# Starting expert slots while the second routing ends, with a first chunk of 16 tiles and six stages

## The chip, the cores and the metric

The kernel runs on one core of a Trainium2 chip. The metric is device time in microseconds (us), median of the runs.

## The reference, cut to what matters

x has 8192 tokens (128 graphs of 64 nodes) of 128 channels. A graph layer comes first and a mixture of experts follows.

```
x = x + gnn(layernorm(x), adj, ...)      # aggregate, linear 128->256, batchnorm, relu, linear 256->128, batchnorm
flat = layernorm(x)                      # 8192 rows of 128
probs = softmax(flat @ router_w.T)       # 8 experts
topk_probs, topk_idx = top_k(probs, 2)   # divided by their sum (+ 1e-09)
h = silu(flat @ w1[e].T) * (flat @ w3[e].T)      # 341 wide
x = x + sum over the token's two experts of gate * (h @ w2[e].T)
```

## The kernel before

Rows are held as 64 tiles of 128 tokens, in 16 groups of four tiles. After the second batchnorm of the graph layer, a loop over the 16 groups runs on four engines. ScalarE applies the batchnorm (`bn_apply`), TensorE transposes the group back to rows (`back_to_rows`), ScalarE copies it from PSUM (`gx_out`), GpSimd adds it to x (`residual`, L316), TensorE transposes the new rows (`x_cols`), ScalarE copies them (`xT_out`), and TensorE makes the router's logits. VectorE takes row statistics (`row_stats`, L603).

Routing is done in two chunks, of 20 and 44 tiles (`CHUNKS`). `route(c)` on VectorE selects each token's two experts (L626 to L636), TensorE counts them (`ranks`, L853 and L856), VectorE scans the counts (L654) and adds them to ranks, which gives every token its place in each expert's list (L658). ScalarE makes two exponentials (`exps`) for the gates. The end of `route` (L660 to L670) reduces places and gates and raises `routed`.

GpSimd then sends each tile's rows to their places in a list in DRAM, `list1`, with one indirect DMA for a tile (L326). The lists are worked on in slots of 128 rows of one expert. Phase 1 (71 slots, `FIRST`) serves each token's first expert and reads `list1`; its results are stored in `list2`, at the place of the second expert (L333). Phase 2 serves the second expert, in 71 slots more, and writes the output (L339). A slot's expert and row come from small tables (`etab`, `rtab`) that VectorE computes in four steps (`table`).

The slots of phase 1 are released in stages. A stage may begin once the tiles up to its entry of `STAGE_ENDS` are sent and its table is made; `DUE` says how many slots that allows: 13, 29 and 71. SyncE's queue (L248 to L256) waits for a stage's table and sends, loads its slots into a ring of 40, and goes on. In stage 1 it first issues `pads()`: a blank block behind the end of each of the eight lists, for `list1` and `list2`, 16 DMAs, which need the counts (`counted`, L725).

Within a slot g: ScalarE normalises the rows (`z_rows`, L450, two slots ahead), TensorE transposes them (L888), ScalarE takes the high half (L455) and VectorE the low half (L737), TensorE makes the products with w1 and w3 (L902), ScalarE the silu (L459), VectorE the gated product (L741), TensorE transposes and multiplies with w2 (L909, L917), VectorE adds into the rows (L747). Engines run their instructions in the order in which they are written. `between(g)` puts table steps on VectorE behind slot g's work. TensorE reads the experts of four slots at a time from `etab` (`fetch`), behind the products of a slot g with g % 4 == 2, for slots g+2 to g+5.

Of the kernel before, what the change touches and what calls it, by code (L numbers as in the profile page):

```python
# [4 lines left out]
P = 128  # L5
B, N, C = 128, 64, 128
TOK = B * N
T = TOK // P
# [13 lines left out]
CHUNKS = (20, 44)  # L22
STAGE_ENDS = (20, 36, 64)
# [22 lines left out]
def build(nc, x, adj, gw1, gw2, gvec, rw, w13, w2, out):  # L46
# [11 lines left out]
    with ExitStack() as ctx:  # L58
# [34 lines left out]
        d, dd, key, pf = (part(E * NTX) for _ in range(4))  # L93
# [12 lines left out]
        before = sb("before", [P, P])  # L106
# [25 lines left out]
        lane = sb("lane", [1, 7, E + 1])  # L132
# [8 lines left out]
        psL = [ps[:, b, :] for b in (5, 2)]  # L141
        psR = [6 * 512, 7 * 512 - E * CHUNKS[1]]
# [21 lines left out]
        bnout, outT_mm, gx_ev, x2_ok = sem("bnout"), sem("outT_mm"), sem("gx_ev"), sem("x2_ok")  # L164
# [3 lines left out]
        sel_ok, rank_mm = sem("sel_ok"), sem("rank_mm")  # L168
# [12 lines left out]
        def phase(g):  # L181

            return (0, FIRST) if g < FIRST else (FIRST, NI)


        @block.sync
        def _(sp):
# [79 lines left out]
        def _(gp):  # L267
# [44 lines left out]
            def residual(g):  # L312

                gp.wait_ge(gx_ev, g + 1)
                a = rows[:, g * GT:(g + 1) * GT, 0:C]
                gp.tensor_tensor(a, a, gx[:, g % 2, :].rearrange("p (t c) -> p t c", c=C), ALU.add).then_inc(x2_ok, 1)  # L316

            LATE = 3
            for g in range(GR - LATE):
                residual(g)  # L320
            for c, nt in enumerate(CHUNKS):
                gp.wait_ge(routed, c + 1)
                for t in range(chunk0[c], chunk0[c] + nt):
                    if t in (2, 4, 6):
                        residual(GR - LATE + t // 2 - 1)
# [19 lines left out]
        def _(act):  # L345
# [62 lines left out]
            def gx_out(g):  # L408
                act.wait_ge(outT_mm, g + 1)
                if g >= 2:  # L410
                    act.wait_ge(x2_ok, g - 1)
                S.activation(gx[:, g % 2, :], psT[g % 2], ACT.Copy).then_inc(gx_ev, 1)  # L412
# [13 lines left out]

            AHEAD = 4
            G0 = CHUNKS[0] // GT
            act.wait_ge(split, 2 * E)
            for g in range(AHEAD):  # L430
                bn_apply(g)
                if 1 <= g < 3:
                    gx_out(g - 1)
            for g in range(GR):
                xT_out(g)
                if g + 2 < GR:
# [45 lines left out]
        def _(dve):  # L482
# [111 lines left out]
            dve.wait_ge(consts, 11 + 2 * len(sizes))  # L594
            begin(V.tensor_copy(lane[:, 0, :], lanes))
# [3 lines left out]

            def row_stats(g):  # L600
                dve.wait_ge(x2_ok, g + 1)
# [4 lines left out]
            def sum_stats(c):  # L606
                g0, g1 = chunk0[c] // GT, (chunk0[c] + CHUNKS[c]) // GT
                for g in range(g0, g1):
                    ins = row_stats(g)
                ins.then_inc(stat_ok, 1)  # L610
                stats(1)
                ln_stats(slice(chunk0[c], chunk0[c] + CHUNKS[c]))

            def route(c):
                t0, nt = chunk0[c], CHUNKS[c]
                n, m = E * nt, E * (nt + 1)
# [13 lines left out]
                link(V.tensor_tensor(te(m1), over_t(rev), over_e(k1), ALU.is_equal))  # L630
# [5 lines left out]
                V.tensor_tensor(te(m2), over_t(rev), over_e(k1), ALU.is_equal).then_inc(sel_ok, 1)  # L636
# [16 lines left out]
                for k in range(TOPK):  # L653
# [4 lines left out]
                link(V.tensor_tensor(place[:, 0:2 * n].rearrange("p (k t e) -> p k t e", k=2, e=E), ranked,  # L658
                                     runs[:, :, :, 1:nt + 1].rearrange("p k e t -> p k t e"), ALU.add))
# [3 lines left out]
                with nc.allow_low_precision(reason="places are whole numbers below 2**24"):  # L663
                    begin(V.tensor_reduce(place1[:, tiles], te(spot), AX, ALU.add))
                    link(V.tensor_reduce(rows[:, tiles, PLACE].bitcast(i32),
                                         te(spot[:, n:2 * n]), AX, ALU.add))
                link(V.scalar_tensor_tensor(den, s, 1e-9, e2, ALU.mult, ALU.add))
                link(V.tensor_scalar(den, den, 1.0, None, ALU.add))
                link(V.reciprocal(rows[:, tiles, GATE], den))
                V.tensor_tensor(rows[:, tiles, GATE + 1], e2, rows[:, tiles, GATE], ALU.mult).then_inc(routed, 1)  # L670
                return runs
# [44 lines left out]
            sum_stats(0)  # L716
            runs = route(0)
            for step in range(STEPS):
                stage_table(step, 0, runs, CHUNKS[0])
            sum_stats(1)  # L720
            runs = route(1)
            for step in range(STEPS):
                stage_table(step, 1, runs, STAGE_ENDS[1] - CHUNKS[0])
            with nc.allow_low_precision(reason="places are whole numbers below 2**24"):
                V.tensor_copy(ctab[:, :].rearrange("p (k e) -> p k e", k=2),  # L725
                              runs[0:1, :, :, CHUNKS[1]]).then_inc(counted, 1)
# [254 lines left out]
```

## Time and profile before

| what | us |
|---|---|
| median of three runs (480.6 to 481.66) | 481.63 |
| the profiled execution's own time | 480.44 |
| its span | 478.6 |
| TensorE matmuls busy | 432.5 (90%) |
| VectorE busy | 291.8 (61%) |
| ScalarE busy | 275.3 (58%) |
| GpSimd busy | 279.9 (58%) |

TensorE is busy nine tenths of the span, in matmuls whose ends are modelled. The other engines are each busy some six tenths, and which of them holds the others depends on the stretch: the graph layers up to about 98 us, routing up to about 163 us, then phase 1 up to 314 us and phase 2 to the end.

### The profile page before, as it was taken

What the parts mean: (1) busy time and instruction counts of PE and PEld (TensorE: products, weight loads), DVE (VectorE), ACT (ScalarE), POOL (GpSimd) and SP (SyncE); (2) the same over time, 40 slices, a digit from 0 to 9 for tenths busy, and PEclk for the clock granted to TensorE, in tenths of its full rate; (3) what the DMA queues carried; (4) which work ended last, traced back from release to release, by engine and by line L of the source; (5) the groups of instructions that cost most, each with busy time, mean ns of one, the idle gap of its engine ahead of it and who ended that gap; (6) DMA issues with size and microseconds to landing.
All of it is one profiled execution on the core that took longest, in us unless ns stands there. A gap on an engine that the chain in (4) does not pass through costs nothing.

```text
span 478.6 us, 10148 instructions
## 1 busy us (share of the span) xinstructions
PE 432.5 (90%) x2891; PEld 384.2 (80%) x2891; DVE 291.8 (61%) x843; ACT 275.3 (58%) x659; POOL 279.9 (58%) x310
## 2 busy tenths in 40 slices
PE   0899989989781699999999999989999999999992
PEld 0666644478680499999999999979999999999992
DVE  5869648848789585558555555515555555555551
ACT  2588779179730376666666666505555555555551
POOL 3999753035587677777777774422445444454443
PEclk9999989999855699999999999999999999999998
DMA  7800242000011465315754221136763331010100
GB/s 211 247 9 1 83 124 74 0 1 1 11 38 57 106 190 124 94 59 159 194 161 136 96 93 57 69 78 193 208 190 109 86 102 35 29 35 31 32 31 17
DMA packets 38497, 42.74 MB, mean 89 GB/s; under 512 B 6895, under 2 KB 31518, under 8 KB 38448
## 3 DMA queue, kind: packets, MB, share of 16 engines
q1 hardware_dynamic: 30720, 24.92, 20.3%
q0 software_dynamic: 7728, 17.19, 10.4%
q8 instruction: 28, 0.46, 0.4%
q14 instruction: 21, 0.17, 0.1%
HBM read 23.08 MB, written 20.39 MB: 91 GB/s over the span
## 4 chain that ended last, share of the span: by engine, by line
PE 83%; DVE 7%; POOL 4%; ACT 2%; issue 2%; DMA 0%; POOLq 0%; SPq 0%; ACTq 0%; DVEq 0%
PE ps L902 27%; PE ps L917 19%; PE ps L909 9%; PE ps L787 6%; PE ps L808 5%; PE ps L792 4%; PE ps L888 3%; PE ps L779 3%; PE ps L842 2%; PE ps L834 2%; POOL list L326 1%; POOL rows L316 1%; PE ps L825 1%; PE ps L814 1%; POOL arena L300 1%
## 5 line engine op out<-in xcount | busy, mean ns | idle before, releaser
L741 DVE TENSOR_TENSOR big<-ps,big 128x341 f32<-128x341 f32 x142 | 72.9, 513 | 112.1 <-ACT big L459 111.9
L902 PE MATMUL ps<-w13s,zTh 128*128 x568 | 124.7, 341 | 0.0
L339 POOL DMA_INDIRECT out_rows<-big x71 | 69.7, 981 | 86.7 <-DVE big L747 80.6
L917 PE MATMUL ps<-w2s,hTs 114*128 (+1 forms) x852 | 118.5, 275 | 0.2
L459 ACT ACTIVATE big<-ps 128x341 f32<-128x341 f32 x142 | 64.5, 454 | 93.7 <-PE ps L902 93.0
L917 PEld LDWEIGHTS ps<-w2s,hTs 114*128 114x128 f32 (+1 forms) x852 | 106.2, 191 | 0.6 <-issue 0.6
L333 POOL DMA_INDIRECT list<-big x71 | 70.3, 990 | 31.5 <-DVE big L747 16.3
L902 PEld LDWEIGHTS ps<-w13s,zTh 128*128 128x128 f32 x568 | 88.3, 191 | 0.0
L326 POOL DMA_INDIRECT list<-rows,place x64 | 61.9, 968 | 23.8 <-issue 17.9
L909 PE MATMUL ps<-ident,big 128*114 128x128 f32 x426 | 69.8, 272 | 1.2 <-DVE big L741 0.7
L463 ACT ACTIVATE hTs<-ps 114x384 f32<-114x384 f32 x142 | 69.0, 486 | 2.4 <-PE ps L909 2.0
L902 PE MATMUL ps<-w13s,zTl 128*128 x284 | 67.7, 320 | 0.0
L909 PEld LDWEIGHTS ps<-ident,big 128*114 128x114 f32 x426 | 53.2, 134 | 5.5 <-DVE big L741 1.8
L455 ACT ACTIVATE zTh<-ps 128x128 fp32r<-128x128 f32 x142 | 39.3, 277 | 31.7 <-PE ps L888 31.7
L737 DVE TENSOR_TENSOR zTl<-ps,zTh 128x128 fp32r<-128x128 f32 x142 | 41.3, 291 | 22.0 <-ACT zTh L455 13.3
L747 DVE SCALAR_TENSOR_TENSOR big<-ps,big 128x128 f32<-128x128 f32 x142 | 49.8, 351 | 3.8 <-PE ps L917 3.8
L902 PEld LDWEIGHTS ps<-w13s,zTl 128*128 128x128 f32 x284 | 48.8, 188 | 0.0
L300 POOL TENSOR_SCALAR arena<-rows,mean,rstd 128x128 f32<-128x128 f32 x48 | 37.4, 791 | 8.3 <-DVE rows L560 8.3
L888 PE MATMUL ps<-ident,big 128*128 128x128 f32 x142 | 39.5, 278 | 1.7 <-DVE zTl L737 1.6
L450 ACT ACTIVATE big<-big 128x128 f32<-128x128 f32 x71 | 35.1, 494 | 8.9 <-DMA big<-list 8.9
L316 POOL TENSOR_TENSOR rows<-rows,st 128x512 f32<-128x512 f32 x16 | 18.9, 1184 | 30.0 <-ACT st L412 29.9
L792 PE MATMUL ps<-gw1s,ident 128*128 128x256 f32 x94 | 23.3, 409 | 7.5 <-DVE rows L670 7.0
(148 smaller groups left out, 506.3 us busy)
## 6 DMA issues: line engine op xcount, KB each, us to landing
big<-list SPq DMA_DIRECT2D x71, 131.0 KB, 2.2
big<-list SPq DMA_DIRECT2D x71, 67.0 KB, 2.4
st<-w_t SPq DMA_DIRECT2D x8, 341.0 KB, 6.2
list<-blank SPq DMA_DIRECT2D x9, 131.0 KB
list<-big POOLq DMA_INDIRECT x71, 2.7
out_rows<-big POOLq DMA_INDIRECT x71, 2.3
list<-rows,place POOLq DMA_INDIRECT x64, 2.3
w2s<-w_t SPq DMA_DIRECT2D x8, 114.0 KB
```

Of the source, the lines that this page charges most:

```text
L326: gp.indirect_dma_start(list1, bass.IndirectOffsetOnAxis(place1[:, t:t + 1], 0), rows[:, t, :], None).then_inc(sent[sum(t >= n for n in ST ...
L333: gp.indirect_dma_start(list2, bass.IndirectOffsetOnAxis(ring[:, i, PLACE:PLACE + 1].bitcast(i32), 0), ring[:, i, :], None, bounds_check=E ...
L339: gp.indirect_dma_start(out, bass.IndirectOffsetOnAxis(ring[:, i, HOME:HOME + 1].bitcast(i32), 0), ring[:, i, 0:C], None, bounds_check=TOK ...
L459: S.activation(sil[:, g % 2, :], ps13[g % 2][:, 0:HF], ACT.Silu).then_inc(silu_ok, 1)
L463: S.activation(hTs[:, g % 2, :], psh, ACT.Copy).then_inc(hT_ok, 1)
L741: V.tensor_tensor(hsl[:, g % 2, 0:HF], ps13[g % 2][:, HF:2 * HF], sil[:, g % 2, :], ALU.mult).then_inc(h_ok, 1)
L747: V.scalar_tensor_tensor(ring[:, i, 0:C], psy[g % 2], ring[:, i, gate:gate + 1], ring[:, i, 0:C], ALU.mult, ALU.add).then_inc(y_ev, 1)
L792: mm(ps[:, bank, 0:HID], ident[:, :], gw1s[:, :], start=True, stop=True)
L888: nc.tensor.transpose(psz, ring[:, i, ROW1:ROW2], ident[:, :]).then_inc(zT_mm, 1)
L902: ins = mm(o, z[:, b, :], w13_at(e, part, c0, n), start=st, stop=sp_)
L909: ins = nc.tensor.transpose(psh[:, j * P:(j + 1) * P], hsl[:, g % 2, j * KC:(j + 1) * KC], ident[:, :])
L917: ins = mm(psy[g % 2], hTs[0:k, g % 2, j * P:(j + 1) * P], w2_at(e, j, k), start=(j == 0), stop=(j == 2))
```

## The change

It does the following.

- The first chunk has 16 tiles, the second 48. There are six stages, which allow 9, 13, 19, 27, 39 and 71 slots.
- The first chunk's selection keeps three of its intermediate arrays in PSUM (`sel0`) and not in SBUF. Two comparisons take `key` in place of the constant `rev` (L630 and L636 of before).
- The sums of x and the graph layer's output are made by VectorE, straight from PSUM, for the groups 0 to 3 and 12 to 15 (`sums`); GpSimd and ScalarE keep groups 4 to 11. GpSimd's sends no longer have sums between them.
- `route` ends with the places and raises `placed`. TensorE waits for `placed` of the second chunk in place of `routed`. The rest, `route_end`, runs directly for the first chunk, and for the second one behind slots 0 and 1, with the copy of the counts.
- The tables of stages 1 to 5 are made between slots, in steps behind the slots 2, 6, 10, 16 and 24 and the three slots after each; the table of phase 2 is made behind slots 32 to 35.
- ScalarE gets small activations (`table_of`) that load the tables of Exp, Sqrt and Silu at places written out; the first root and exponentials come one group earlier.
- In SyncE's queue `pads()` stands ahead of the wait for stage 1's table.

```diff
-CHUNKS = (20, 44)
-STAGE_ENDS = (20, 36, 64)
+CHUNKS = (16, 48)
+STAGE_ENDS = (16, 20, 26, 34, 46, 64)
...
+        n0 = E * CHUNKS[0]
+        sel0 = [ps[:, 5, (k + 1) * n0:(k + 2) * n0] for k in range(3)]
...
             for s in range(STAGES):
-                sp.wait_ge(tabled, s + 1)
                 if s == 1:
                     pads()
+                sp.wait_ge(tabled, s + 1)
...
+        SUM0, SUM1 = 4, 12
...
-                if g == G0 + 2:
+                if g == G0 + 1:
                     root(slice(0, CHUNKS[0]))
+                    table_of(ACT.Exp, 0)
                 if g == G0 + 5:
                     exps(0)
+                    table_of(ACT.Sqrt, 1)
             root(slice(CHUNKS[0], T))
+            table_of(ACT.Exp, 2)
             exps(1)
+            table_of(ACT.Silu, 3)
...
+            def sums(g):
+                dve.wait_ge(outT_mm, g + 1)
+                a = rows[:, g * GT:(g + 1) * GT, 0:C]
+                V.tensor_tensor(a, psT[g % 2].rearrange("p (t c) -> p t c", c=C), a, ALU.add).then_inc(x2_dve, 1)
...
+            def route_end(c, step):
...
+                if step == 1:
+                    all_done()
+                    link(V.scalar_tensor_tensor(den, s, 1e-9, e2, ALU.mult, ALU.add))
+                    link(V.tensor_scalar(den, den, 1.0, None, ALU.add))
+                    link(V.reciprocal(rows[:, tiles, GATE], den))
+                    V.tensor_tensor(rows[:, tiles, GATE + 1], e2, rows[:, tiles, GATE], ALU.mult).then_inc(routed, 1)
+                    return
+                dve.wait_ge(placed, c + 1)
                 link(V.tensor_tensor(spot[:, 0:2 * n], place[:, 0:2 * n], pair[:, 0:2 * n], ALU.mult))
                 dve.wait_ge(ex_out, 2 * c + 2)
                 begin(V.tensor_reduce(s, te(dd), AX, ALU.add))
...
+            sums(0)
+            for g in range(1, G0):
+                sums(g)
+                row_stats(g - 1)
...
+            STEPS = 4
+            STAGE_AT = (2, 6, 10, 16, 24)
 
             def between(g):
 
-                if 2 <= g < 2 + STEPS:
-                    stage_table(g - 2, 2, runs, CHUNKS[1])
-                elif 24 <= g < 24 + STEPS:
-                    table(g - 24, FIRST, FIRST, runs[0:1, 1, :, CHUNKS[1]], lane[:, 6, :], True)
+                if g < 2:
+                    route_end(1, g)
+                if g == 1:
+                    with nc.allow_low_precision(reason="places are whole numbers below 2**24"):
+                        V.tensor_copy(ctab[:, :].rearrange("p (k e) -> p k e", k=2),
+                                      runs[0:1, :, :, CHUNKS[1]]).then_inc(counted, 1)
+                for k, g0 in enumerate(STAGE_AT):
+                    if g0 <= g < g0 + STEPS:
+                        a, b = DUE[k], DUE[k + 1]
+                        table(g - g0, a, b - a, runs[0:1, 0, :, STAGE_ENDS[k + 1] - CHUNKS[0]], lane[:, 0, :],
+                              k + 1 == STAGES - 1)
+                if 32 <= g < 32 + STEPS:
+                    table(g - 32, FIRST, FIRST, runs[0:1, 1, :, CHUNKS[1]], lane[:, 6, :], True)
...
-            pe.wait_ge(routed, len(CHUNKS))
+            pe.wait_ge(placed, len(CHUNKS))
```

VectorE, from the second chunk's places (`ps,ran`) into the first slots. Before, the whole end of the routing and four table steps stand ahead of slot 0 (the last rows of the routing are shown, `ctab` is the counts):

```order
L658 TENSOR_TENSOR arena<-ps,ran 128x704 [waits dseq]
L660 TENSOR_TENSOR arena<-arena 128x704 [waits dseq]
L662 TENSOR_REDUCE sm<-arena 128x44 [waits ex_out,dseq]
L664 TENSOR_REDUCE place<-arena 128x44
L665 TENSOR_REDUCE rows<-arena 128x44
...
L725 CAST ctab<-ran 1x16
L737 TENSOR_TENSOR zTl<-ps,zTh 128x128 [waits zh_ok] x2
```

With the change the low halves of slots 0 and 1 (`zTl`) and slot 0's gated product (`big<-ps,big`) follow the places directly:

```order
L677 TENSOR_TENSOR arena<-ps,ran 128x768 [waits dseq]
L796 TENSOR_TENSOR zTl<-ps,zTh 128x128 [waits zh_ok] x2
L800 TENSOR_TENSOR big<-ps,big 128x341 [waits silu_ok]
L696 TENSOR_TENSOR arena<-arena 128x768 [waits placed]
L698 TENSOR_REDUCE sm<-arena 128x48 [waits ex_out,dseq]
L700 TENSOR_REDUCE place<-arena 128x48
L701 TENSOR_REDUCE rows<-arena 128x48
L796 TENSOR_TENSOR zTl<-ps,zTh 128x128 [waits zh_ok]
L800 TENSOR_TENSOR big<-ps,big 128x341 [waits silu_ok]
...
L692 RECIPROCAL rows<-sm 128x48 [waits dseq]
L693 TENSOR_TENSOR rows<-sm,rows 128x48 [waits dseq]
L784 CAST ctab<-ran 1x16
```

The end of the routing and the counts moved behind the gated products of slots 0 and 1.

SyncE's queue around the padding writes, before. `rtab` rows are register loads for up to four slots, `big<-list1` is the load of a slot, and `ctab` is the register load for the eight padding writes behind it. 13 slots are loaded ahead of this place:

```order
L218 TENSOR_LOAD rtab
L244 ISA
L244 DMA big<-list1 128x134
L218 TENSOR_LOAD ctab [waits counted,tabled]
L228 ISA
L228 DMA list1<-blank 128x134
...
L218 TENSOR_LOAD ctab
L228 ISA
L228 DMA list2<-blank 128x262
...
L218 TENSOR_LOAD rtab [waits sent1]
```

With the change 9 slots are loaded ahead of it:

```order
L239 TENSOR_LOAD rtab
L265 ISA
L265 DMA big<-list1 128x134
L239 TENSOR_LOAD ctab [waits counted]
L249 ISA
L249 DMA list1<-blank 128x134
...
L239 TENSOR_LOAD ctab
L249 ISA
L249 DMA list2<-blank 128x262
...
L239 TENSOR_LOAD rtab [waits sent1,tabled]
```

The writes stand four slots further forward in the queue, and the loads of slots 9 and later stand behind them.

## Rows read from the trace of the kernel before

**Rows 1.** the page: the chain that ended last, shares by engine
```profile
PE 83%; DVE 7%; POOL 4%; ACT 2%; issue 2%; DMA 0%; POOLq 0%; SPq 0%; ACTq 0%; DVEq 0%
```

**Rows 2.** the chain that ended last, in order of time: start, duration, what
```profile
70.40 24.03 PE ps L808 x56
...
165.21 1.28 ACT L459
...
226.99 0.94 PE ps L902 x6
...
305.18 0.94 PE ps L902 x6
```

**Rows 3.** timeline of TensorE: start us, us, what, idle before
```profile
65.01 5.40 PE L814 MATMUL ps<-big,gw2s 128*128 128x512 f32 x8 [1.75 <-ACT big L399]
...
159.00 4.63 PE L792 MATMUL ps<-gw1s,ident 128*128 128x256 f32 x10 [7.03 <-DVE rows L670]
...
163.43 0.42 PE L888 MATMUL ps<-ident,big 128*128 128x128 f32 x1
...
176.24 0.88 PE L902 MATMUL ps<-w13s,zTh 128*128 x4
...
180.70 0.90 PE L902 MATMUL ps<-w13s,zTh 128*128 x4
```

**Rows 4.** timeline of VectorE, between the two graph layers and the slots
```profile
89.44 0.75 DVE L583 TENSOR_SCALAR big<-ps,vec 128x512 f32 x1
...
114.05 1.10 DVE L630 TENSOR_TENSOR arena<-num,sm 128x160 bf16<-128x160 f32 x1
...
126.47 0.32 DVE L662 TENSOR_REDUCE sm<-arena 128x20 f32<-128x160 f32 x1 [2.41 <-ACT sm L425]
...
130.46 1.75 DVE L701 TENSOR_SCALAR etab<-arena 1x13 int32<-1x13 f32 x1
...
132.78 8.38 DVE L603 BATCH_NORM_STATS2 st<-rows 128x6 f32<-128x128 f32 x43
...
143.85 0.52 DVE L626 TENSOR_REDUCE sm<-ps 128x44 f32<-128x352 f32 x1 [1.46 <-PE ps L842]
...
154.02 1.39 DVE L658 TENSOR_TENSOR arena<-ps,ran 128x704 f32<-128x704 f32 x1
...
161.83 0.16 DVE L725 CAST ctab<-ran 1x16 int32<-1x16 f32 x1
```

**Rows 5.** timeline of ScalarE: routing, then one slot
```profile
121.38 0.81 ACT L406 ACTIVATE big<-big,bnsh,bnsc 128x512 f32<-128x512 f32 x1
...
180.59 0.49 ACT L450 ACTIVATE big<-big 128x128 f32<-128x128 f32 x1
...
180.98 0.28 ACT L455 ACTIVATE zTh<-ps 128x128 fp32r<-128x128 f32 x1
```

**Rows 6.** timeline of SyncE's queue: DMAs issued, merged
```profile
159.44 8.01 SPq L244 DMA_DIRECT2D big<-list  x13
...
168.25 10.11 SPq L228 DMA_DIRECT2D list<-blank  x16
```

**Rows 7.** SyncE's register loads (L218), and the landing of slot loads (L244)
```profile
L218 SPq TENSOR_LOAD <-rtab x37: 292/876/1262, 158.7 to 387.7; - x37
...
DMA to landing us min/median/max: 2.0/2.4/4.0
```

**Rows 8.** timeline of VectorE: the last step of a table between slots
```profile
176.41 0.35 DVE L747 SCALAR_TENSOR_TENSOR big<-ps,big 128x128 f32<-128x128 f32 x1
...
178.18 0.06 DVE L707 MEMSET lane<- 1x1 f32 x1
```

**Rows 9.** timeline of GpSimd: second chunk's first row send, phase 1's last
```profile
159.22 0.95 POOL L326 DMA_INDIRECT list<-rows,place  x1 [1.99 <-DVE rows L670]
...
315.38 0.99 POOL L333 DMA_INDIRECT list<-big  x1 [0.30 <-issue]
```

**Rows 10.** busy time by window; after POOL comes PE's granted clock
```profile
66.00:68.00 2.00, 2.00 (x3) 0.67 (x2) 0.00 (x0) 2.00 (x4) 0.99 (x1) 0.50 0.60 202
```

More of the change, by code:

```diff
@@ L91, in part @@
             return arena[:, used[0] - n:used[0]]
-        d, dd, key, pf = (part(E * NTX) for _ in range(4))
+        selx = [part(E * NTX) for _ in range(3)]
+        dd = part(E * NTX)
         place, spot = (part(TOPK * E * NTX) for _ in range(2))
@@ L183, in phase, with on_pool, summed, rows_read @@
             return (0, FIRST) if g < FIRST else (FIRST, NI)
+        SUM0, SUM1 = 4, 12
+        def on_pool(g):
+            return SUM0 <= g < SUM1
+        def summed(g):
+            if on_pool(g):
+                return x2_pool, g - SUM0 + 1
+            return x2_dve, g + 1 if g < SUM0 else g + 1 - (SUM1 - SUM0)
+        def rows_read(g):
+            return (gx_ev, g - SUM0 + 1) if on_pool(g) else summed(g)
         @block.sync
@@ L311, in _ @@
             gp.wait_ge(consts, 11 + 2 * len(sizes))
-            def residual(g):
-                gp.wait_ge(gx_ev, g + 1)
+            for g in range(SUM0, SUM1):
+                gp.wait_ge(gx_ev, g - SUM0 + 1)
                 a = rows[:, g * GT:(g + 1) * GT, 0:C]
[L316 to L320, printed above, removed]
+                gp.tensor_tensor(a, a, gx[:, g % 2, :].rearrange("p (t c) -> p t c", c=C), ALU.add).then_inc(x2_pool, 1)
             for c, nt in enumerate(CHUNKS):
@@ L604, in row_stats @@
                 return ins
[L606 to L612, printed above, removed]
             def route(c):
                 t0, nt = chunk0[c], CHUNKS[c]
+                d, key, pf = sel0 if c == 0 else selx
                 n, m = E * nt, E * (nt + 1)
@@ L664, in route @@
                     begin(V.tensor_reduce(place1[:, tiles], te(spot), AX, ALU.add))
[L665 to L671, printed above, removed]
+                    begin(V.tensor_reduce(rows[:, tiles, PLACE].bitcast(i32),
+                                          te(spot[:, n:2 * n]), AX, ALU.add))
             def table(step, n0, n, ends, done, partly):
@@ new lines, in _ @@
+            runs = route(0)
+            route_end(0, 0)
+            route_end(0, 1)
+            first = runs[0:1, 0, :, CHUNKS[0]]
+            late = range(SUM1, GR)
+            for k, g in enumerate(late):
+                sums(g)
+                if k < 2:
+                    table(2 * k, 0, DUE[0], first, lane[:, 0, :], False)
+                    table(2 * k + 1, 0, DUE[0], first, lane[:, 0, :], False)
+                else:
+                    row_stats(G0 + 2 * k - 4)
+                    row_stats(G0 + 2 * k - 3)
@@ new lines, in _ @@
+            for g in range(G0 + 4, GR):
+                ins = row_stats(g)
+            ins.then_inc(stat_ok, 1)
+            stats(1)
+            ln_stats(slice(CHUNKS[0], T))
+            runs = route(1)
+            STEPS = 4
+            STAGE_AT = (2, 6, 10, 16, 24)
+            def between(g):
+                if g < 2:
[11 more added lines that the diff above has]
+                    table(g - 32, FIRST, FIRST, runs[0:1, 1, :, CHUNKS[1]], lane[:, 6, :], True)
@@ L829, in x_cols @@
             def x_cols(g):
-                pe.wait_ge(x2_ok, g + 1)
+                pe.wait_ge(*summed(g))
                 if g >= 2:
```

56 lines of the change are left out of this document (29 added, 27 removed).

## The prediction

> **What bounds the kernel now.** I read the chain that ended last first. By engine it is 83% TensorE [rows 1]. The chain in order of time shows the two slot phases as one unbroken TensorE loop: from 226.99 to 305.18 there are 38 slots, so a slot costs 2.058 us, and nothing else in that stretch matters [rows 2]. So the 142 slots cost what they cost, and the change can only move three things: when the first slot starts, whether the loop is interrupted, and the seam between the phases. Next, the timeline of TensorE: it idles 7.03 us until the second routing ends, warms up for 4.43 us and transposes slot 0 at 163.43 [rows 3]. VectorE before it is a nearly closed chain: the first routing ends 1.75 us after its exponentials at 126.47, then the first table, the row statistics, and the second routing from 143.85 [rows 4]. Last, the queues that feed slots: SyncE loads 13 slots from 159.44, then issues the 16 padding writes from 168.25 to 178.36 [rows 6]; GpSimd sends the rows of the second chunk from 159.22 and stores the last slot of phase 1 at 315.38 [rows 9]. Below, "product g" is the first matmul of slot g (L902): product 6 begins at 176.24, product 8 at 180.70 [rows 3].
>
> **The front, from 98 us to slot 0.** The first four sums go from two steps (ScalarE, GpSimd) to one VectorE operation. The nearest row for it is 0.75 for 128x512 out of PSUM [rows 4]. That saves one hop of about 1 us. The first exponentials move one group of four tiles forward; the activation behind which they now stand ended at 122.2 [rows 5]. It comes 1.0 earlier by the hop, and about 1.1 later because the exponential's table load (1.28, as the one at 165.21 [rows 2]) now sits in a ScalarE that is nearly full. So they end at 122.7, where VectorE took them up at 126.47 [rows 4]: 3.8 us gained. From there to 132.78 VectorE needed 6.3 us for the end of the first routing and the table; of those about 1.6 were one blocked operation, 1.75 long at 130.46 [rows 4], and GpSimd has no sum to do at that time any more: 4.7. Then four sums (3.0), 48 tiles of statistics at 8.38/43 each (9.4) and the scaling (1.3): the second selection begins at 141.1. Logits don't hold it, so the 1.46 of waiting at 143.85 goes too [rows 4]. Eleven selection operations of 0.52 and a gap of 0.04, for 48 tiles in place of 44, are 6.6; ranks, scans and places, 5.5 in the trace (149.9 to the end of the 1.39 at 154.02 [rows 4]), become 6.0. TensorE is released at 153.7 in place of 159.00, **5.3 us earlier**, and slot 0 stands at 158.1.
>
> That selection works out of PSUM takes away waits such as the 1.10 at 114.05, among neighbours of 0.32 [rows 4]. I give it no term, because the first routing then waits for the exponentials, as now for 2.41 [rows 4]. The Trainium skill (SBUF — State Buffer, SBUF: two separate sides) says that VectorE with two SBUF inputs and a GpSimd operation that reads SBUF lock each other out for a whole instruction; by it each such wait would be up to a GpSimd sum. By the rows the gain is covered, by the rule alone one would count some 3 us.
>
> **The first slots.** What left the front is not gone: spot, three reductions, the gate chain and the counts (158.95 − 155.41 = 3.5, here 3.7 for 48 tiles) now stand in VectorE's queue between slots 0, 1 and 2. Behind them waits the low half of z for slot 2, and TensorE for that. Of the first part (2.4) 1.9 shows; the second (1.3) ends just when TensorE would ask. The silu's table, loaded in advance, gives back 0.6 of its 1.28 [rows 2], since the first products end only then. Product 6 comes at 172.8, against 176.24: **3.4 ahead**. Up to here the change is a gain.
>
> **The padding writes.** They need the counts, which VectorE now copies after slot 1's gated product: slot 0 at 158.1, its product gated at 161.6, 2.4 of routing, 0.9 for slots 2 and 1, 1.3 of routing: 166.2. Now 9 slots are loaded ahead of the writes, before it was 13; behind them in the same queue stands slot 9. So: 166.2, plus 0.8 (the gap from 167.45 to 168.25) plus 10.1 for 16 writes [rows 6], plus a register load of 0.9 and a landing of 2.4 [rows 7]: slot 9's rows are there at 180.5. ScalarE stands in order: it normalises the rows of slot g+2 ahead of the high half of slot g+1 (180.59, then 180.98 [rows 5]), so product 8 begins 1.1 to 1.2 after the landing, at 181.7. By the beat it would begin at 176.9. **TensorE idles 4.8 us**, and product 8 is **1.0 later than before** (180.70). Mark that the earlier start of the slots can't help this: the counts move with the slots.
>
> **Tables that are just in time.** A table's last step starts behind slot g's VectorE work and ended at 178.24 [rows 8], 2.0 after product 6, so 4.06 after product 5; with 6 or 8 slots in it and not 42 I take 3.7. In the third stage (slots 13 to 18) that is step 9: SyncE loads slot 13 at 3.7 + 0.9, it lands at 7.0 after product 9, and ScalarE would want it at 4.0. Less the 1.1 that ScalarE stands ahead, **2.0 lost**. In the fourth (slots 19 to 26) the rows come in time, but TensorE fetches the experts of slots 16 to 19 together, with a register load of about 0.9 behind the table: 4.6, against 3.3 at which it would go on: **1.2 lost**. In the second stage the same wait lies under the padding stall. The later tables have five and more slots of room; steps for them that fill VectorE's slack add perhaps **0.2**. The Trainium skill (DMA: Bandwidth & Descriptors, Latency and other measured facts) puts a register load at no less than about 0.6 us; the trace's median is 0.876. By the page's figure each of the two losses would be 0.3 smaller.
>
> **The clock.** TensorE ran at half its rate (0.50, 1.2 GHz) at 66 to 68 us [rows 10], after 1.75 us of idling [rows 3]: 8 matmuls took 5.40, where 56 at full rate took 24.03 [rows 2], so 2.0 were lost. At slot 0 the clock is low too, warm-up or not. An idle of 4.8 in the midst of slots I expect to cost the same, **2.2** with the transposes around it. Bounds: 0 if it stays at 2.4 GHz, 4.5 if it falls again at the third stage.
>
> **The seam.** GpSimd's sends start 7 us later (166.4 against 159.22) and are 48, not 44. At 1.265 and 1.29 apiece (a row's length and its gap of 0.30 [rows 9]) they take 60.7, and 70 stores 90.3: the last store can start at 317.4, against 315.38. With slots that end 6.7 later it has caught up by then, and costs nothing.
>
> **Sum.** 1.0 + 2.0 + 1.2 + 0.2 + 2.2 = 6.6, on the profiled execution's own time of 480.44 (its span of 478.6 and 1.8 around it): 487.0. The median of the runs, 481.63, lies 1.2 above that execution; I say **487.5**.
>
> **Rivals.**
> - *The stall comes, the clock stays up.* For it: the shorter gaps in the slots leave it at 2.4 GHz, and TensorE was full for 18 us before. Against: [rows 10]. 480.4 + 4.4, with the runs' offset 485.3. Chance 0.22.
> - *The clock falls twice*, again at the waits of the third stage: 489.5 to 492. Chance 0.14.
> - *Not slower: the feed holds.* The mechanism is SyncE's queue: if the padding writes took 5 us and not 10.1, slot 9 would land in time, and the loop would run 3.4 ahead. What decides is whether the landing comes before 175.6. Then tables still cost 3.2, and GpSimd's last store at 317.4, its landing (2.3) and the load (2.4) let phase 2 begin at 322.1, where the trace has it begin at 321.8. So even then nothing is won: 480 to 482. Faster than that needs the tables early too and the counts by 163: about 478. For it speaks only that my times of the front are sums of many terms; against it that 16 writes took 10.11. Chance 0.17, 0.06 of it faster.
> - The likeliest, as summed, 486 to 489: 0.47. Its own range is 485.8 to 489.
>
> **Numbers.** A change of 0.3% (1.4 us) is about what can be told from none. The front's sum may be off by 1.5 either way, and that moves everything one to one; the clock's bounds are the widest. The range of 481.8 to 490.5 leaves out most of the second fall and of the case in which the feed holds. Slower 0.83, same 0.11, faster 0.06.
>
> **What would show it.** TensorE released near 153.7 and slot 0 near 158; the 16 writes from 167, slot 9 landing near 180.5, a TensorE gap of 4 to 5 us before product 8, followed by a granted clock of 0.5; then gaps near slots 12 and 14. I am wrong if the writes end before 172, if VectorE's routing ends before slot 1, or if the seam opens later than the slots alone would have it.

## The result, and the profile after

The changed kernel takes **493.88 us** in the median of four runs (493.43 to 497.31), the kernel before 481.64 beside it. The ratio is 1.0288, 95% interval 1.026 to 1.0316: slower by 12.2 us, where I had forecast 487.5, in a range of 481.8 to 490.5. A later batch gave the same code 491.27 us in six runs from 486.29 to 495.8, while the kernel before stayed within 479.79 to 482.04. That spread is a finding of its own. All ratios leave out runs that took over 1.5% longer than the fastest of the same kernel, medians and ranges don't, so that a ratio need not be the quotient of two medians, and one kernel below, with two such runs of four, has none.

The chain that ended last, shares by engine, of the changed kernel (before: [rows 1]):

```profile
PE 79%; DVE 9%; ACT 2%; SPq 2%; issue 2%; DMA 2%; POOL 1%; POOLq 0%; ACTq 0%; DVEq 0%
```

SyncE's queue and a DMA, at 0% before, have 2% each: the padding stall. But the larger loss is ahead of it. TensorE's timeline of the changed kernel, the lines that answer to [rows 3]:

```profile
114.98 1.06 PE L901 MATMUL ps<-rwc,aggT 128*128 128x8 f32 x8 [0.88 <-ACT aggT L432]
...
117.74 1.71 PE L901 MATMUL ps<-rwc,aggT 128*128 128x8 f32 x8
119.30 1.09 PE L884 MATMUL ps<-ident,big 128*128 128x128 f32 x4
...
158.88 4.63 PE L851 MATMUL ps<-gw1s,ident 128*128 128x256 f32 x10 [3.69 <-DVE arena L677]
163.31 0.42 PE L947 MATMUL ps<-ident,big 128*128 128x128 f32 x1
...
178.60 0.87 PE L961 MATMUL ps<-w13s,zTh 128*128 x4
...
181.90 0.87 PE L961 MATMUL ps<-w13s,zTh 128*128 x4
...
188.72 0.48 PE L947 MATMUL ps<-ident,big 128*128 128x128 f32 x1 [4.63 <-DVE zTl L796]
188.85 1.49 PE L961 MATMUL ps<-w13s,zTh 128*128 x4
```

TensorE is released for its warm-up at 158.88, as before (159.00), not at 153.7. Between two lines of the same eight logit matmuls (L901) the duration goes from 1.06 to 1.71. The windows say why (the changed kernel; after POOL comes PE's granted clock):

```profile
116.00:118.00 2.00, 2.00 (x15) 1.82 (x15) 0.84 (x4) 1.88 (x5) 1.43 (x2) 0.72 0.00 0
118.00:144.00 26.00, 25.45 (x123) 25.35 (x123) 15.58 (x72) 10.20 (x18) 15.51 (x16) 0.50 0.10 33
...
180.00:188.00 8.00, 3.24 (x25) 3.05 (x25) 1.56 (x8) 1.08 (x3) 6.17 (x7) 1.00 0.97 196
188.00:190.00 2.00, 1.28 (x5) 1.28 (x6) 1.54 (x7) 1.61 (x6) 1.39 (x3) 0.64 0.11 36
190.00:192.00 2.00, 2.00 (x11) 1.93 (x10) 0.58 (x2) 0.88 (x3) 1.67 (x2) 0.51 0.24 73
192.00:194.00 2.00, 2.00 (x17) 1.98 (x17) 0.85 (x5) 1.16 (x5) 1.42 (x2) 1.00 0.21 71
```

The clock fell from 2.4 to 1.2 GHz near 117 us and stayed there for the rest of the group loop, though the profile has TensorE busy for 25.45 of the next 26 us. A group of four tiles then takes 3.30 us (six from 116.91 to 136.72); at full rate it takes 1.7 to 2.1 (117.37, 119.11, 121.22 in the other execution of the same code, below).

The kernel before has the same fall, ten us later. A line of its TensorE, then two of its windows:

```profile
126.91 1.81 PE L842 MATMUL ps<-rwc,aggT 128*128 128x8 f32 x8 [1.02 <-ACT aggT L418]
```

```profile
126.00:128.00 2.00, 1.09 (x6) 1.10 (x6) 1.41 (x6) 2.00 (x6) 0.00 (x0) 0.75 0.00 0
...
132.00:140.00 8.00, 6.72 (x31) 6.23 (x32) 7.92 (x43) 1.79 (x3) 6.85 (x8) 0.50 0.12 36
```

In both kernels TensorE has just idled behind a table load of ScalarE, for 1.02 us before and for 0.88 us here. The change loads the exponentials' table at 112.95 us and no longer at 124.63, and so brings such a gap forward to a place with half of the groups still to come.

VectorE's timeline of the changed kernel, answering to [rows 4]:

```profile
117.13 0.24 DVE L670 COPY ps<-num 128x8 f32<-128x8 f32 x2 [2.73 <-PE ps L915]
...
125.44 0.28 DVE L698 TENSOR_REDUCE sm<-arena 128x16 f32<-128x128 f32 x1 [6.20 <-ACT sm L439]
...
130.35 0.69 DVE L624 TENSOR_TENSOR rows<-ps,rows 128x512 f32<-128x512 f32 x1 [1.56 <-PE ps L884]
...
137.57 7.80 DVE L629 BATCH_NORM_STATS2 st<-rows 128x6 f32<-128x128 f32 x40
...
146.55 0.55 DVE L645 TENSOR_REDUCE sm<-ps 128x48 f32<-128x384 f32 x1
...
157.38 1.45 DVE L677 TENSOR_TENSOR arena<-ps,ran 128x768 f32<-128x768 f32 x1
164.08 0.29 DVE L796 TENSOR_TENSOR zTl<-ps,zTh 128x128 fp32r<-128x128 f32 x1 [5.25 <-ACT zTh L475]
```

ScalarE waits for TensorE's transposes ahead of them (1.86 and 1.52), so the first exponentials end at 125.34 (I had 122.7). Each of the last sums waits for TensorE's transposes too (1.56, and twice 1.0 more), and the second selection begins at 146.55 in place of 141.1. The last line is a thing I had not looked for: VectorE stands idle for 5.25 us while TensorE warms up.

SyncE's queue in the changed kernel, and from the chain the landing of slot 9, answering to [rows 6]:

```profile
149.97 5.18 SPq L265 DMA_DIRECT2D big<-list  x9
172.99 9.10 SPq L249 DMA_DIRECT2D list<-blank  x16
...
182.19 1.32 SPq L239
...
183.69 3.97 DMA big<-list
```

Slot 9's load is issued at 183.69 and lands 3.97 later. That is the greater part of the stall ahead of product 8, with the half clock after it in the windows above.

### The profile page after: what moved, and what is told of

Read it like the earlier page. It is cut to its first block, busy times and chain, and to the rows that moved or that the text cites. A ratio compares the mean times of both kernels' runs of the same rounds, so it can differ in the third digit from the quotient of the medians.

```text
span 491.8 us, 10188 instructions
## 1 busy us (share of the span) xinstructions
PE 440.9 (90%) x2891; PEld 394.3 (80%) x2891; DVE 294.3 (60%) x899; ACT 272.1 (55%) x655; POOL 270.5 (55%) x302
## 4 chain that ended last, share of the span: by engine, by line
PE 79%; DVE 9%; ACT 2%; SPq 2%; issue 2%; DMA 2%; POOL 1%; POOLq 0%; ACTq 0%; DVEq 0%
PE ps L961 25%; PE ps L976 17%; PE ps L968 9%; PE ps L846 6%; PE ps L867 5%; PE ps L851 4%; PE ps L947 3%; PE ps L838 3%; PE ps L901 3%; PE ps L884 2%; DVE st L629 2%; PE ps L893 1%; SPq L249 1%; DMA big<-list 1%; PE ps L873 1%
## 5 line engine op out<-in xcount | busy, mean ns | idle before, releaser
L961 PE MATMUL ps<-w13s,zTh 128*128 x568 | 126.4, 345 | 0.0
L961 PEld LDWEIGHTS ps<-w13s,zTh 128*128 128x128 f32 x568 | 89.7, 194 | 0.1
L846 PE MATMUL ps<-aggT,gw1s 128*128 128x512 f32 x64 | 30.0, 593 | 0.0
L838 PEld LDWEIGHTS ps<-ahat,arena 128*128 128x128 f32 x128 | 18.2, 208 | 14.4 <-issue 12.3
```

Source lines behind the costliest of these rows:

```text
L846: mm(psH[b][:, h, :], gw1s[:, h * P:(h + 1) * P], aggT[:, b, :], start=True, stop=True).then_inc(hid_mm, 1)
L961: ins = mm(o, z[:, b, :], w13_at(e, part, c0, n), start=st, stop=sp_)
```

## Experiments

Eleven kernels in three batches, each batch beside the kernel before on its own chip; "release" is the first matmul of the warm-up. A filling is one or two matmuls whose result nobody reads, put where TensorE would idle.

| kernel | median us (lowest to highest, runs) | ratio, interval |
|---|---|---|
| no loop tables | 488.97 (486.2–494.64, 5) | 1.0113, 1.008–1.0146 |
| filling | 486.42 (485.87–491.89, 4) | 1.0153, 1.0089–1.0218 |
| padding late | 492.12 (489.67–494.12, 4) | 1.0235, 1.0185–1.0284 |
| five stages | 490.49 (489.12–492.54, 4) | 1.0203, 1.0161–1.0244 |
| ends in the warm-up | 481.93 (478.1–486.79, 4) | none |
| ends, tables early | 477.9 (473.66–482.9, 10) | 0.9942, 0.9904–0.9979 |
| the same, one filling | 474.25 (473.14–479.78, 5) | 0.9887, 0.9847–0.9927 |
| before, released at the places | 479.08 (477.25–480.8, 10) | 0.9989, 0.9964–1.0015 |
| the change again | 491.27 (486.29–495.8, 6) | 1.0204, 1.0169–1.0238 |
| the change, three fillings | 487.31 (485.54–487.94, 5) | 1.0117, 1.0093–1.0141 |
| ends, tables early, three fillings | **474.84** (474.05–475.26, 5) | **0.9866, 0.9844–0.9888** |

The kernel before had medians of 480.64, 479.71 and 481.46 in the three batches (kernels 1 to 4, 5 to 8, 9 to 11). Its executions spread over 1.9, 4.7 and 2.3 us there, so numbers of two batches are compared with care.

### The front and the clock

**No loop tables.**

```diff
                     root(slice(0, CHUNKS[0]))
-                    table_of(ACT.Exp, 0)
...
                     exps(0)
-                    table_of(ACT.Sqrt, 1)
```

> The changed kernel without the two small activations that load ScalarE's tables of Exp and Sqrt inside the loop over groups; the Exp table is then loaded just ahead of the first exponentials, at group 9. Theory C (the clock: the 1.28 us table load at 112.95 leaves TensorE idle for 0.88 us at 114.1, its granted clock falls to 0.5 at 117 and stays there to the end of the loop, so each group takes 3.31 us and not 1.96): the clock stays at 1.0 until about 124 us, five to six groups more run at full rate, TensorE is released from the second routing near 154 to 156 and not at 158.88, and the kernel takes 489 to 491. Rival D (the new front is slow of itself: the ranks one group earlier, the VectorE sums, the waits for GpSimd's first sums at 107.8 and 111.7): the clock falls at 117 all the same, release at 158 to 160, time 493 to 495.

The table load went to 121.01 us, ahead of the exponentials themselves; TensorE's gap went with it, and the clock fell behind the gap in its new place. TensorE's timeline, then its windows, of this kernel:

```profile
123.25 1.56 PE L899 MATMUL ps<-rwc,aggT 128*128 128x8 f32 x8 [0.99 <-ACT aggT L432]
124.66 1.09 PE L882 MATMUL ps<-ident,big 128*128 128x128 f32 x4
```

```profile
122.00:124.00 2.00, 1.01 (x8) 0.77 (x7) 1.08 (x6) 1.99 (x6) 0.00 (x0) 0.91 0.00 0
124.00:144.00 20.00, 14.89 (x72) 14.79 (x72) 17.36 (x81) 6.49 (x10) 14.71 (x16) 0.50 0.15 48
```

Release at 154.34, product 8 at 182.79. The clock held 6 us longer than in the changed kernel, so some three more groups ran at full rate, where the expectation had five or six.

**Filling.** Two matmuls that nobody reads, in the 0.88 us that TensorE idled on the table load.

```diff
                 x_cols(g)
+                if g == CHUNKS[0] // GT + 3:
+                    warm(6, 2)
                 if g > 0:
                     logits(g - 1)
```

> The changed kernel with two more warming matmuls (four rows of 0.22 us, output not used) on TensorE ahead of the logits for which it idled at 114.1: work added, nothing taken away. Theory C: if the idle time lets the clock fall, filling it holds the clock at 1.0 past 117, and the kernel is faster though it does more: release near 153 to 156, time 488 to 491. Rival D: the fill costs nothing or up to 0.9 us, release at 158.9 to 160, time 494 to 495.

Its timeline of TensorE, and a window:

```profile
113.98 1.03 PE L851 MATMUL ps<-gw1s,ident 128*128 128x256 f32 x4
115.02 1.06 PE L901 MATMUL ps<-rwc,aggT 128*128 128x8 f32 x8
...
153.39 2.93 PE L851 MATMUL ps<-gw1s,ident 128*128 128x256 f32 x6 [3.69 <-DVE arena L677]
```

```profile
118.00:124.00 6.00, 4.95 (x44) 4.46 (x43) 2.77 (x11) 5.46 (x11) 2.82 (x3) 1.00 0.01 3
```

Work was *added* to TensorE, and the profiled execution is 7.7 us shorter in span (484.1 against 491.8), with the release at 153.39 where I had predicted 153.7. The padding late and the five stages of the same batch (below) keep the gap, and their clock fell behind it, at about 119 and 117 us. This reads like proof that the gap makes the clock fall. The next batch showed that it isn't that simple: two kernels with this same 0.88 us gap, unfilled (ends in the warm-up; ends, tables early), kept 1.00 past it in their profiled executions. So I ran the change itself again.

**The change again.** No edit.

> The changed kernel once more, nothing edited, on the chip of the two runs beside it. In its four executions so far the mean granted clock was 0.927 to 0.936, and the profiled one lost 1.35 us in each of some twenty groups after TensorE's clock fell at about 117 us; yet two kernels with the same instructions up to there kept 1.00 past it in their profiled executions. Theory L (the fall at 117 us is a matter of chance from one execution to the next): most executions are at 493 to 497 us with a mean clock of 0.93, some lie 4 to 8 us lower with a clock of 0.94 to 0.95, and the range of the executions is over 5 us. Theory S (this instruction stream always falls there, and the other two differed by something later in the program): all executions lie within 492 to 498 us.

Theory L in kind: the executions spread over 9.5 us, 486.29 to 495.8, though only two of six lie at 493 or above, not most. (Of the "some twenty groups" of the expectation the timeline has about eight behind 117 us.) The profiled execution was the fastest, and it is the prediction's own case. Its TensorE (timeline), SyncE (timeline), and two windows:

```profile
115.44 1.06 PE L901 MATMUL ps<-rwc,aggT 128*128 128x8 f32 x8 [0.88 <-ACT aggT L432]
...
153.64 4.59 PE L851 MATMUL ps<-gw1s,ident 128*128 128x256 f32 x10 [3.69 <-DVE arena L677]
...
182.10 1.49 PE L961 MATMUL ps<-w13s,zTh 128*128 x4
```

```profile
166.71 9.00 SPq L249 DMA_DIRECT2D list<-blank  x16
177.32 22.91 SPq L265 DMA_DIRECT2D big<-list  x11
```

```profile
118.00:122.00 4.00, 3.77 (x35) 3.54 (x35) 1.65 (x4) 3.50 (x7) 2.37 (x3) 1.00 0.00 0
126.00:128.00 2.00, 2.00 (x19) 2.00 (x17) 1.64 (x8) 1.11 (x2) 1.56 (x2) 0.83 0.20 69
```

The same gap of 0.88 us, and the clock stayed at 2.4 GHz until about 127. One code, two executions: 158.88 and 153.64 at the release, 493.57 and 486.29 us in all.

**Three fillings**, in the change and in the kernel with ends and tables early (below):

```diff
+                if g in (4, 6):
+                    warm(6, 1)
                 x_cols(g)
+                if g == CHUNKS[0] // GT + 3:
+                    warm(6, 2)
```

> The changed kernel with work of no use on TensorE ahead of three of its waits in the group loop: one matmul ahead of the transposes of the groups 4 and 6 (idle 0.36 and 0.23 us on GpSimd's sums), two ahead of the logits of group 6 (idle 0.88 us on ScalarE's table load). Each takes about 0.5 us, so some 0.8 us is added that no wait covers. The kernel with the last of these three alone took 486.4 us against 493.9. Theory G (each idle gap ahead gives the clock an occasion to fall): with all three gone the clock falls more rarely before 126 us than with one gone, median 484 to 487 us, few executions above 489. Theory L (the fall hits at random whatever the gaps are): the executions scatter as those with one gap filled or with none do, 485 to 495 us, and the median is not below the 493.9 us of the changed kernel by more than 3 us.

> The kernel with the second selection's ends and counts in TensorE's warm-up and the five later tables built up at the slots 0, 4, 8, 16 and 24, now with all three fillings of the group loop. With one filling it took 473.1 to 479.8 us, median 474.3, and its slowest execution was one in which the clock fell at about 109 us, ahead of the filling and behind the two gaps on GpSimd's sums. Theory G: those two filled, no such execution comes, all of them lie at 473 to 476 us, ratio to the kernel before 0.985 to 0.990. Theory L: it scatters over 473 to 483 us as before, with a ratio of 0.987 to 0.997.

Theory G fits both better, with the first median 0.3 above its range. The clean pair is the changed kernel with and without the fillings, in one batch on one chip: all five executions within 2.4 us against six over 9.5 (6.8 without the longest), and ratios of 1.0117 and 1.0204 whose intervals don't meet. For the other kernel the five with fillings lie within 1.2 us and the ten without within 9.2 (473.66 to 482.9), but those ten ran on the chip on which the kernel before spread over 4.7 us as well, so part of the narrowing can be the chip's. With one filling, two of nine executions stood apart (491.89, 479.78). The second of them was profiled: the clock fell behind a gap of 0.37 us on GpSimd's sums, ahead of the filling, and came back behind the filling. Lines of TensorE's timeline and windows of that kernel (ends, tables early, one filling):

```profile
107.20 0.66 PE L892 MATMUL ps<-ident,rows 128*128 128x128 f32 x4 [0.37 <-POOL rows L336]
...
116.48 1.91 PE L850 MATMUL ps<-gw1s,ident 128*128 128x256 f32 x4
```

```profile
108.00:110.00 2.00, 2.00 (x16) 2.00 (x16) 1.18 (x4) 1.39 (x4) 0.80 (x2) 0.73 0.00 0
110.00:118.00 8.00, 8.00 (x37) 7.73 (x36) 3.35 (x14) 6.10 (x11) 3.48 (x3) 0.50 0.00 0
118.00:120.00 2.00, 2.00 (x15) 1.90 (x15) 0.00 (x0) 0.00 (x0) 0.00 (x0) 0.71 0.00 0
```

The last line matters for the reading. From 110 to 118 us TensorE had no gap at all and stayed at 1.2 GHz; the filling (L850) ran from 116.48, closed no gap there, and near 119 the clock was back at 2.4 GHz. In the three profiles in which the clock fell near 117 to 119 with nothing filled it did not come back before the loop's end. So a filling may help by the matmuls that it adds as much as by the gap that it closes. A kernel with the same matmuls away from the gaps would tell the two apart; none was run.

### The padding writes

**Padding late:** `pads()` at stage 3 and not at stage 1.

```diff
-                if s == 1:
+                if s == 3:
                     pads()
```

> The changed kernel with the 16 padding writes issued after the loads of the first three stages (19 slots) and not of the first (9). Theory P (the writes ahead of slot 9's load in SyncE's queue cost the TensorE gap of 5 us before product 8, and the clock that falls in it costs 1.4 more): product 8 comes at 184.5 to 186 in place of 188.85, held only by the table of stage 1 that is just in time, with no product at half rate; time 489 to 490. Rival (slot 9 waits for its rows to be sent, or for its table, whatever the writes do): product 8 stays within 1 us of 188.85, and the time at 493 to 494.5.

SyncE's timeline and ScalarE's line at slot 9's landing, of this kernel:

```profile
197.11 9.79 SPq L249 DMA_DIRECT2D list<-blank  x16
```

```profile
185.07 0.49 ACT L470 ACTIVATE big<-big 128x128 f32<-128x128 f32 x1 [2.25 <-DMA big<-list]
```

Product 8 comes 3.36 after product 7, not 6.95, and there is no half clock behind it (1.00 in the window 188 to 190). The writes themselves cost what they did, 9.79 us; but slot 9's rows now wait for stage 1's table, and product 8 is still 1.3 late, and slot 19 stands behind the writes (product 18 comes 4.49 after product 17), which the expectation of 489 to 490 had left out. The time of 492.12 misses it: the ratio of 1.0235 is not told from the change's 1.0288, as their intervals overlap.

**Ends in the warm-up.** The whole of `route_end(1)` and the copy of the counts go into VectorE's 5.25 idle us.

```diff
             runs = route(1)
+            route_end(1, 0)
+            route_end(1, 1)
+            with nc.allow_low_precision(reason="places are whole numbers below 2**24"):
+                V.tensor_copy(ctab[:, :].rearrange("p (k e) -> p k e", k=2),
+                              runs[0:1, :, :, CHUNKS[1]]).then_inc(counted, 1)
...
-                if g < 2:
-                    route_end(1, g)
-                if g == 1:
-                    with nc.allow_low_precision(reason="places are whole numbers below 2**24"):
-                        V.tensor_copy(ctab[:, :].rearrange("p (k e) -> p k e", k=2),
-                                      runs[0:1, :, :, CHUNKS[1]]).then_inc(counted, 1)
```

> The changed kernel with one move on VectorE: the end of the second routing and the copy of the counts stand directly behind the release of TensorE (where VectorE idled for 5.25 us while TensorE warmed up), not behind slots 0 and 1. Theory P (padding writes wait for the counts, slot 9 for the padding writes): the writes run from 164 to 173, slot 9 no longer waits for them but only for its table, product 2 comes 1.9 us earlier, product 8 at 183 in place of 188.85, no product at half rate; time 486 to 487.5. Rival (slot 9 waits for its table or its rows, and the order in the queue only hides that): product 8 at 187 or later, time 491 to 493.

VectorE's timeline of this kernel, first and last line of what moved, and SyncE's:

```profile
153.25 0.96 DVE L696 TENSOR_TENSOR arena<-arena 128x768 f32<-128x768 f32 x1
...
156.87 0.15 DVE L777 CAST ctab<-ran 1x16 int32<-1x16 f32 x1
158.18 0.29 DVE L795 TENSOR_TENSOR zTl<-ps,zTh 128x128 fp32r<-128x128 f32 x1 [1.15 <-ACT zTh L475]
```

```profile
158.18 9.52 SPq L249 DMA_DIRECT2D list<-blank  x16
```

VectorE is done before slot 0 needs it, the writes run from 158.18, and products 2 to 6 follow each other at 2.06. Product 8 comes at 175.64, 17.0 behind product 0, where the change's execution with the same clock in the group loop (the one of 486.29) has 23.0. The expectation had product 8 at 183, since it started from the execution in which the clock had fallen early. What is left are the waits for tables, of 1.1 and 0.8 us at products 7 and 8, and those at 11, 12 and 15: so of the stall ahead of product 8, 1.9 us is not the writes' but the table's, and stays without them.

### The tables that are just in time

**Five stages**, which allow 9, 16, 27, 41 and 71 slots: slots 9 to 15 come with one table, slots 16 to 26 with the next.

```diff
-STAGE_ENDS = (16, 20, 26, 34, 46, 64)
-STAGE_AT = (2, 6, 10, 16, 24)
+STAGE_ENDS = (16, 23, 34, 48, 64)
+STAGE_AT = (2, 8, 16, 28)
```

> The changed kernel with five stages, up to 9, 16, 27, 41 and 71 slots (tiles 16, 23, 34, 48, 64), and table steps from slots 2, 8, 16 and 28 on: every table but the first is done two slots or more ahead of its use. Theory T (the tables just in time cost 2.2 us at products 11 and 12 and 1.0 at product 15): those gaps go, time 490.3 to 491. Rival (the gaps are the register loads' own or those of the sends, and go elsewhere): time 493 to 494.5.

From product 9 the products follow each other at 2.06: 192.77, 194.82, 196.88, 198.94, up to 205.12 for product 15, 12.35 us for six; in the changed kernel 192.34 to 207.95, 15.61. So the just-in-time tables cost 3.3 behind product 9.

**Ends and tables early:** the edit above, and the tables of stages 1 to 5 behind the slots 0, 4, 8, 16, 24.

> As the run before it, and the table steps of the first three stages two slots earlier (from slots 0, 4 and 8 on, six stages kept). Theory T (tables that are just in time): no gap at products 7 to 9, 11, 12 or 15; product 8 at 180.8, 2 us earlier than in the run before it, and 3.2 more further on: time 481 to 483. Rival (the gaps come from the sends, or from GpSimd at the seam): 484 to 486.

Every product from product 2 (161.33) on comes about 2.06 after the one before, so the causes in the slots are out. This kernel is faster than the changed one, and than the kernel before by 0.6% (0.2 to 1.0). **With one filling**:

> As the run before it, and two warming matmuls more on TensorE at group 7, which hold its clock over the table load. Theory C: the release comes at 153.5 and all that follows 5.4 us earlier: 475.5 to 478. Rival S (GpSimd's 48 sends and 71 stores, 151 us from the end of the routing on, bind the seam once the slots are earlier): the last store at 308 to 309 does not bind by its own count, so this rival gives 481 only if the sends start later than 160.

It takes 474.25 us, less than expected, in spite of the execution at 479.78 whose windows are shown above.

### Is the early release worth anything by itself?

**Before, released at the places:** the kernel before, with TensorE waiting for the places of the second routing and not for its end.

```diff
-            pe.wait_ge(routed, len(CHUNKS))
+            pe.wait_ge(placed, len(CHUNKS))
```

> The kernel before, with one part of the change: TensorE waits for the second chunk's places, not for the end of its routing (release of VectorE 3.5 us earlier). Theory R (there the first chunk's 20 sends, which share GpSimd with three sums and land at about 159, hold TensorE just as long): the warm-up starts at 158.5 to 159.2 in place of 159.00, and the time is within 0.5 us of the kernel before. Rival (VectorE alone holds it): warm-up at 155.5, slot 0 about 2.2 us earlier, time 479 to 479.5 where the kernel before has 481.6.

TensorE's timeline of this kernel:

```profile
157.78 4.60 PE L793 MATMUL ps<-gw1s,ident 128*128 128x256 f32 x10 [6.78 <-DMA list<-rows,place]
```

The landing of the first chunk's rows releases it, and no longer VectorE. It starts 1.2 us earlier than in [rows 3], but VectorE's end of the routing, for which it waited before, comes 1.0 earlier in this execution as well (157.96 against 158.95), so the early release itself gains some 0.2. With 20 tiles in that chunk it buys nothing that can be measured.

## Why the prediction was wrong, by its steps

| step | predicted | the change, profiled at 493.57 | the change again, at 486.29 |
|---|---|---|---|
| first exponentials end | 122.7 | 125.34 | 122.63 |
| second selection begins | 141.1 | 146.55 | 141.32 |
| TensorE released | 153.7 | 158.88 | 153.64 |
| counts copied | 166.2 | 171.66 | 165.39 |
| 16 writes, start and length | 167.0, 10.1 | 172.99, 9.10 | 166.71, 9.00 |
| slot 9 lands | 180.5 | 187.66 | 180.92 |
| product 8 | 181.7 | 188.85 | 182.10 |
| its own time | 487.0 | 493.57 | 486.29 |

**The failed step is the front's term**, "TensorE is released at 153.7 in place of 159.00, 5.3 us earlier": in the first profiled execution it is 0.1. The sentence in it that is wrong is "Logits don't hold it". Every duration in that sum was of a TensorE at 2.4 GHz or of VectorE. The trace of the kernel before already had the clock at 1.2 GHz from 127 us on, behind a gap on a table load; the sum priced the earlier table load on ScalarE alone (1.1) and put what it does to TensorE at nothing. At 1.2 GHz TensorE sets the pace of the loop. It holds ScalarE, so the exponentials end 2.7 later than in the other execution, and the sums (1.56, 1.03 and 1.07 of waiting), which with the statistics behind them lose 2.5 more: 5.2 at the release. What VectorE and ScalarE did there was priced well: eleven operations of the first selection out of PSUM, of 0.29 or 0.30 and none blocked, a sum 0.69 where I had 0.75; that the first selection's gain vanishes in waits is there too (2.73 and 6.20 behind it). The point of the fall differs between two executions of one code, about 117 and about 127 us. The Trainium skill (TensorE: Matmul & The Clock Gate, What's actually happening) says that the number of matmuls that one and the same kernel runs before its clock first rises differs from run to run. What it states of the rise is here true of the fall. So a single number for the front was wrong in form too: of ten executions it fits two (486.29 and 488.21), if one goes by their times. Of the rivals, the second fall of the clock, at the third stage, gave 489.5 to 492; there was a further fall, but in a stretch for which I had none.

**The first slots:** right in kind and up to 1.2 short. Routing's first part stands in VectorE's queue, and 1.56 and 2.02 of it show at product 2 in the two executions (predicted 1.9). Product 6 is 15.3 and 15.9 behind slot 0's transpose, where I had 14.7. The terms named in the prediction give less still: 12.8 as before, 1.9 more and 0.6 back are 14.1, product 6 at 172.2 and not at 172.8. The forecast of the time doesn't use that number.

**The padding writes:** right in kind and in the sum's 1.0 for product 8 (1.4 in the execution whose front came as predicted). From product 6 to product 8 it takes 10.25 and 8.13 us, where two slots at the beat take 4.12: a stall of 6.1 and 4.0, predicted 4.8. Some 2 us of it lies with stage 1's table: the kernel with the ends in the warm-up keeps 1.9. The first execution's is longer because its first products ran at half rate (1.48 against 0.89) and held the counts up by 1.0. Of the pieces, the writes are 1.0 shorter, the register load is 1.32 and not 0.9, and the landing is 3.97 and not 2.4. In the stretch from 180 to 188 the DMA engines were 97% busy, and GpSimd sent rows then as well. The Trainium skill (DMA: Bandwidth & Descriptors, Issuing engines are not separate DMA queues) says that all issuers' DMAs run on the same 16 engines and interleave. The longer landing fits that; no run here takes GpSimd's sends away from it. That the counts hang on the slots is shown by the kernel that takes them out from between: writes at 158.18.

**The clock after the stall:** right, 1.4 to 1.5 in place of 2.2 (product 9 comes 3.49 after product 8, not 2.06). It did not fall again at the third stage.

**Tables:** right in amount. In the changed kernel 8.39 us from product 9 to 12 against 6.19 before, 2.2 (predicted 2.0); product 15 is 1.0 late (1.2). By the five stages they are 3.3 together. The path was right for half of it: I had the 2.0 as a late landing of slot 13, but product 11 is 1.2 late because TensorE waits for the table itself (0.99, VectorE's L738) to fetch the experts of slots 12 to 15, the way I had seen for product 15 alone; the landing's share is the 1.0 at product 12.

**The seam:** right that it costs nothing. Phase 2's warm-up on TensorE begins at 326.69, 0.40 us behind the last slot's matmuls.

**The sum** for the execution of 486.29: 1.4 at product 8, 1.5 for the clock, 1.4 and 1.0 for the tables (products 9 to 12 in 7.56, product 15 after 3.08), and 0.5 that is left behind product 15 and not traced further: 5.8, against 6.6 predicted. The execution of 493.57 has the front's 5.2 on top, 1.5 more up to product 8 and 0.8 more at products 9 to 12.

**Left open.** What makes the clock fall in one execution and not in another. It fell in the group loop in all thirteen profiles, the kernel before among them, and each time TensorE had had a gap of 0.37 to 1.07 us in the few us ahead. The gaps of 0.99 to 1.07, on a table load, were each followed by a fall, in ten of ten profiles that reached them at 2.4 GHz. The gap of 0.88, on a table load too, was followed by one in three of six: in the others it was passed unharmed. In the two profiles with the three earlier gaps filled the clock fell only behind the next table load, at about 123 and 127. That is a strong pattern and not yet a cause, since the fillings also added matmuls. That in the other executions of 490 to 497 us the clock fell at the same place is likely by their times and was not seen.

## What to carry to other kernels

A sum of durations holds at the clock at which they were measured: read the granted clock along the whole stretch that the change touches, note what TensorE waited for ahead of each fall, and ask whether the change moves that wait. Where a chain feeds on TensorE, work it out at 1.2 GHz too, and give the two results chances, instead of one sum. Before moving work off the path, look for an idle stretch of the same engine that is already there: VectorE's 5.25 us beside TensorE's warm-up took in what between the slots kept SyncE's queue waiting. And if one kernel's executions spread much wider than those of the kernel beside it, profile it twice before explaining it.

## What the runs showed of the hardware

- TensorE stayed at 1.2 GHz from 118 to 144 us of the changed kernel, though the profile has it busy for 25.45 of those 26 us; in the kernel before, at 1.2 GHz from 66 to 68 us, it ran at full rate again from 70.40 [rows 2, 3, 10].
- In thirteen of thirteen profiles the clock fell in the group loop, each time behind a gap of TensorE of 0.37 to 1.07 us, twelve times for the first time behind one on a ScalarE table load (0.88 to 1.07 us).
- Four matmuls of no use, some 0.5 us each, in gaps of TensorE of 0.36, 0.23 and 0.88 us made the changed kernel 4.0 us faster in the median of one batch (491.27 to 487.31) and narrowed its executions from 9.5 us to 2.4.
- Slot 9's load (67 KB) behind the 16 writes (eight of 67 KB, then eight of 131 KB) landed 3.97 us after its issue, 3.60 in the other execution, where 2.4 was the median before [rows 7].
